# A graph layer on one core: smaller first loads, finer waits, six banks and a later copy ahead of the edge loop

### Which function is being tuned?

```python
ei = jnp.concatenate([x[src], edge_attr], axis=-1)
core = jnp.maximum(ei @ W1 + b1, 0.0) @ W2 + b2
gate = jax.nn.sigmoid(ei @ Wg + bg)
msg = gate * core
agg = jax.ops.segment_sum(msg, dst, num_segments=x.shape[0])
out = agg + x
mu = jnp.mean(out, axis=-1, keepdims=True)
var = jnp.var(out, axis=-1, keepdims=True)
out = (out - mu) * jax.lax.rsqrt(var + EPS) * gamma + beta
...
x = _layernorm(x + out)
```

### What does the change do?

The first piece of x is two tiles (on ScalarE's queue), the second five, the others seven as before. ScalarE rounds the first piece ahead of the table's weights, and weights are rounded and split in two halves, with a wait for each part ahead of the first tile's products. TensorE does 20 products of a constant tile before them. The table's tiles rotate through six banks and no longer through two. The copy of x into the sums moves from SyncE's queue, between the stores, to ScalarE's queue behind the last tile's bias. Six buffers hold window sums, and not two; the additions into the sums begin 12 groups later, and every fourth time two are made until the delay is made up; ScalarE's loop body is three times as long for that.

```diff
@@ -45,8 +45,16 @@
 SUM_ROWS = -(-(N + WIN) // P) * P
 NT = -(-N // P)
 XC = 7
-XCHUNKS = NT // XC
+XTILES = [(0, 2), (2, XC)] + [(t, t + XC) for t in range(XC, NT, XC)]
+XCHUNKS = len(XTILES)
 XN = XC * P
+TB = 6
+SUM_PARTS = -(-N // XN)
+WARM = 20
+NW = 6
+TURN = NW // 2
+OPEN = 4
+LATE = RING + 5 + (NW - 2) * QPG
 NR = 3
 NS = 8
 TS = NS
...
@@ -73,6 +81,7 @@
         ps_h = ps_hb[:].rearrange("p a (c e) -> p a c e", c=2)
         ps_g = ps_gb[:].rearrange("p a (t f) -> p (a t) f", t=2)
         ps_c = ps_cb[:].rearrange("p a (t f) -> p (a t) f", t=2)
+        ps_tab = [b[:, i, :] for b in (ps_hb, ps_gb, ps_cb) for i in range(2)]
         ps_sum = ps_sb[:, 0, 0:H]
         ps_misc = ps_mb[:, 0, :]
...
@@ -124,7 +133,7 @@
         m_hi = sb("m_hi", [P, TPQ, H], F32R)
         m_lo = sb("m_lo", [P, TPQ, H], F32R)
         sel = sb("sel", [P, 2, TPQ, WIN], F32R)
-        win_sum = sb("win_sum", [P, 2, H])
+        win_sum = sb("win_sum", [P, NW, H])
         zero_rows = sb("zero_rows", [P, H])
...
@@ -250,8 +262,13 @@
             sp.dma_start(wtab_raw[:, :, 0:H], w1[0:H, :].rearrange("(c p) f -> p c f", c=2)).then_inc(wtab_loaded, 16)
             sp.dma_start(wtab_raw[:, :, H:], wg[0:H, :].rearrange("(c p) f -> p c f", c=2)).then_inc(wtab_loaded, 16)
-            sp.dma_start(x_raw[:, 0], xT_v[:, :, 0:XN]).then_inc(x_loaded[0], 16)
-            sp.dma_start(x_raw[:, 1], xT_v[:, :, XN:2 * XN]).then_inc(x_loaded[1], 16)
+
+            def load_xT(c):
+
+                at, n = XTILES[c][0] * P, x_cols(c)
+                sp.dma_start(x_raw[:, c % 2, :, 0:n], xT_v[:, :, at:at + n]).then_inc(x_loaded[c % 2], 16)
+
+            load_xT(1)
             for k in range(2):
                 sp.dma_start(we_raw[k * DE:(k + 1) * DE, 0:H], w1[H:H + DE, :]).then_inc(weights_loaded, 16)
                 sp.dma_start(we_raw[k * DE:(k + 1) * DE, H:], wg[H:H + DE, :]).then_inc(weights_loaded, 16)
...
@@ -274,28 +291,17 @@
             for t in range(TPQ):
                 sp.dma_start(b2_b[:, t, :], b2[None, :].to_broadcast([P, H])).then_inc(consts_loaded, 16)
-            def sum_start(c):
-
-                rows = slice(c * XN, min(N, (c + 1) * XN))
-                sp.dma_start(node_sum[rows, :], x[rows, :]).then_inc(node_sum_set, 16)
-
-            sum_start(0)
-
             sp.wait_ge(consts_set, 1)
             sp.dma_start(node_sum[N:N + P, :], zero_rows[:]).then_inc(node_sum_set, 16)
             sp.dma_start(node_sum[N + P:SUM_ROWS, :], zero_rows[0:SUM_ROWS - N - P, :]).then_inc(node_sum_set, 16)
             for t in range(NT):
-                c, tt = t // XC, t % XC
-                if tt == 2 and c + 2 < XCHUNKS:
-                    n = min(XN, N - (c + 2) * XN)
-
-                    sp.wait_ge(x_lo_done, c + 1)
-                    sp.dma_start(x_raw[:, c % 2, :, 0:n],
-                                 xT_v[:, :, (c + 2) * XN:(c + 2) * XN + n]).then_inc(x_loaded[c % 2], 16)
-                if tt == 5 and c + 1 < XCHUNKS:
-                    sum_start(c + 1)
+                for c in range(2, XCHUNKS):
+                    if t == max(1, XTILES[c - 2][1] - XC + 2):
+
+                        sp.wait_ge(x_lo_done, c - 1)
+                        load_xT(c)
                 m = min(P, N - t * P)
                 sp.wait_ge(table_biased, t + 1)
                 sp.dma_start(node_table[t * P:t * P + m, :], tab_out[0:m, t % TS, :]).then_inc(table_stored[t % TS], 16)
...
@@ -363,21 +369,27 @@
         @block.scalar
         def _(act):
+            act.dma_start(x_raw[:, 0, :, 0:x_cols(0)], xT_v[:, :, 0:x_cols(0)]).then_inc(x_loaded[0], 16)
             act.dma_start(bias_tab[:, 0:H], b1[None, :].to_broadcast([P, H])).then_inc(bias_loaded, 16)
             act.dma_start(bias_tab[:, H:], bg[None, :].to_broadcast([P, H])).then_inc(bias_loaded, 16)
-            act.wait_ge(wtab_loaded, 16 * 2)
-            nc.scalar.activation(wtab_hi[:], wtab_raw[:], ACT.Copy).then_inc(w_hi_done, 1)
-
-
-            for c in range(XCHUNKS):
-                n = min(XN, N - c * XN)
+            def x_high(c):
+                n = x_cols(c)
                 act.wait_ge(x_loaded[c % 2], 16 * (c // 2 + 1))
                 if c >= 2:
-                    act.wait_ge(table_mm, (c - 1) * XC)
+                    act.wait_ge(table_mm, XTILES[c - 2][1])
                 nc.scalar.activation(x_hi[:, c % 2, :, 0:n], x_raw[:, c % 2, :, 0:n], ACT.Copy).then_inc(x_hi_done, 1)
-                if c == 1:
+
+            x_high(0)
+            act.wait_ge(wtab_loaded, 16 * 2)
+            for k in range(2):
+                nc.scalar.activation(wtab_hi[:, k], wtab_raw[:, k], ACT.Copy).then_inc(w_hi_done, 1)
+
+
+            for c in range(1, XCHUNKS):
+                x_high(c)
+                if c == 2:
                     act.wait_ge(weights_loaded, 16 * W_LOADS)
                     nc.scalar.activation(we_hi[:], we_raw[:], ACT.Copy).then_inc(w_hi_done, 1)
                     nc.scalar.activation(w2_hi[:], w2_raw[:], ACT.Copy).then_inc(w_hi_done, 1)
...
@@ -436,24 +448,28 @@
                     seed_gate(ps, b, i + 1)
-            act.wait_ge(banks_primed, 1)
+            act.wait_ge(table_biased, NT)
+            for c in range(SUM_PARTS):
+                rows = slice(c * XN, min(N, (c + 1) * XN))
+                act.dma_start(node_sum[rows, :], x[rows, :]).then_inc(node_sum_set, 16)
             more = passes(act)
             with act.Fori(0, more + 1) as ps:
                 pass_start(act, ps)
                 seed_gate(ps, 0, 0)
-                for n in range(2 * RING):
-                    act_cycle(ps, n // RING, n % RING, n=n)
-                with act.Fori(2, BLOCKS) as b:
-                    for i in range(RING):
-                        act_cycle(ps, b, i)
+                for n in range(OPEN * RING):
+                    act_cycle(ps, n // RING, n % RING, n // RING, n=n)
+                with act.Fori(0, (BLOCKS - OPEN) // TURN) as turn:
+                    for u in range(TURN):
+                        for i in range(RING):
+                            act_cycle(ps, turn * TURN + (OPEN + u), i, OPEN + u)
                 for i in range(TAIL):
-                    act_cycle(ps, BLOCKS, i, last=i == TAIL - 1)
+                    act_cycle(ps, BLOCKS, i, BLOCKS, last=i == TAIL - 1)
                 q = ps * QUADS + QUADS
                 seed_core(q - 1)
                 msg_high(q - 2)
-                copy_sum(q - 2, ps * WINS + (WINS - 2), WINS % 2)
+                copy_sum(q - 2, ps * WINS + (WINS - 2), (WINS - 2) % NW)
                 msg_high(q - 1)
-                copy_sum(q - 1, ps * WINS + (WINS - 1), (WINS - 1) % 2)
+                copy_sum(q - 1, ps * WINS + (WINS - 1), (WINS - 1) % NW)
             def deviation(norm):
                 def step(c):
...
@@ -484,30 +500,41 @@
-            pe.wait_ge(w_lo_done, 1)
-            for dst_bank in (ps_gb[:, 0, :], ps_gb[:, 1, :], ps_cb[:, 0, :], ps_cb[:, 1, :]):
-                mm = nc.tensor.matmul(dst_bank, wtab_hi[:, 0, 0:P], wtab_hi[:, 1, :], start=True, stop=True)
-            mm.then_inc(banks_primed, 1)
+            pe.wait_ge(consts_set, 2)
+            for _ in range(WARM):
+                nc.tensor.matmul(ps_misc[:, 0:P], ones[:], ones[:], start=True, stop=True)
             for t in range(NT):
-                c, tt = t // XC, t % XC
+                c = next(c for c in range(XCHUNKS) if t < XTILES[c][1])
+                tt = t - XTILES[c][0]
                 m = min(P, N - t * P)
                 if t == STATS_AT[1]:
-                    pe.wait_ge(consts_set, 2)
                     pe.wait_ge(diag_ready, 1)
                     nc.tensor.matmul(ps_misc[:, 0:2 * WINS], ones[0:WINS, :],
                                      grp_diag[:].rearrange("g a b -> g (a b)"), start=True, stop=True).then_inc(stats_spread, 1)
-                if tt == 0:
+                if tt == 0 and t > 0:
                     pe.wait_ge(x_lo_done, c + 1)
-                if t >= 2:
-
-                    pe.wait_ge(table_biased, t - 1)
-                terms = [(a, b, k) for k in range(2) for a, b in ((x_hi, wtab_hi), (x_hi, wtab_lo), (x_lo, wtab_hi))]
-                for i, (a, b, k) in enumerate(terms):
-                    mm = nc.tensor.matmul(ps_hb[0:m, t % 2, :], a[:, c % 2, k, tt * P:tt * P + m], b[:, k, :],
-                                          start=(i == 0), stop=(i == len(terms) - 1))
+                if t >= TB:
+
+                    pe.wait_ge(table_biased, t - TB + 1)
+                for k in range(2):
+                    if t == 0:
+
+                        pe.wait_ge(w_hi_done, k + 1)
+                        pe.wait_ge(x_hi_done, 1)
+                    xs = slice(tt * P, tt * P + m)
+                    nc.tensor.matmul(ps_tab[t % TB][0:m, :], x_hi[:, c % 2, k, xs], wtab_hi[:, k, :], start=k == 0, stop=False)
+                    if t == 0:
+
+                        pe.wait_ge(w_lo_done, k + 1)
```

(52 more changed lines are left out.)

### Where does the old version spend its time?

One profiled execution on the slowest core, in us unless ns is written; L12 is line 12 of the kernel. 1 busy time (PEld: TensorE's weight loads), 2 busy tenths in 40 slices (PEclk: granted clock), 3 DMA queues, 4 the chain that ended last, 5 costly groups with the idle time before them and its releaser, 6 DMA issues.

```text
span 1538.3 us, 37139 instructions
## 1 busy us (share of the span) xinstructions
PE 1396.2 (91%) x13612; PEld 1322.9 (86%) x13612; DVE 1124.7 (73%) x1600; ACT 1124.5 (73%) x1256; POOL 1120.2 (73%) x946
## 2 busy tenths in 40 slices
PE   6959999999999999999999999999999999999200
PEld 4749999999999999999999999999999999999100
DVE  4536777777777777777777777777777777777697
ACT  2117777777777777777777777777777777777366
POOL 1337777777777777777777777777777777775464
PEclk9979999999999999999999999999999999999655
DMA  9967777777777777777777777777777777776363
GB/s 289 338 223 215 206 196 193 194 194 193 194 194 194 194 194 195 193 194 194 198 194 194 196 194 191 192 193 191 191 193 194 193 193 195 192 194 188 99 210 116
DMA packets 125190, 303.43 MB, mean 197 GB/s; under 512 B 18924, under 2 KB 57286, under 8 KB 125045
## 3 DMA queue, kind: packets, MB, share of 16 engines
q0 software_dynamic: 76640, 227.34, 54.9%
q1 hardware_dynamic: 48229, 75.48, 16.3%
q10 hardware_dynamic: 288, 0.26, 0.1%
HBM read 274.48 MB, written 34.93 MB: 201 GB/s over the span
## 4 chain that ended last, share of the span: by engine, by line
PE 90%; DVE 6%; DMA 2%; ACT 1%; issue 0%; POOL 0%; SPq 0%; ACTq 0%; POOLq 0%; DVEq 0%
PE ps_cb L557 41%; PE ps_sb L571 14%; PE ps_hb L537 12%; PE ps_gb L546 10%; PE ps_hb L522 9%; PE ps_hb L509 4%; DVE n_bn L755 2%; DVE n_nm L783 2%; DVE n_sum L793 1%; DMA x_raw<-in_xT 1%; DMA node_sum<-win_sum,sum_idx 0%; DMA node_table<-n_sum 0%; DVE n_mv L765 0%; ACT n_sum L474 0%; DMA gat<-node_table,src_idx 0%
## 5 line engine op out<-in xcount | busy, mean ns | idle before, releaser
L817 POOL DMA_INDIRECT gat<-node_table,src_idx x832 | 921.8, 1108 | 273.7 <-issue 255.4
L557 PE MATMUL ps_cb<-w_hi,h_hi 128*128 128x256 f32 x1664 | 491.3, 295 | 1.5 <-ACT ps_cb L396 1.3
L557 PE MATMUL ps_cb<-w_hi,h_lo 128*128 128x256 f32 x1664 | 469.4, 282 | 0.0
L557 PE MATMUL ps_cb<-w_lo,h_hi 128*128 128x256 f32 x1664 | 469.1, 282 | 0.0
L693 DVE SCALAR_TENSOR_TENSOR h_lo<-ps_hb,h_hi 128x1024 fp32r<-128x1024 f32 x208 | 254.8, 1225 | 250.0 <-ACT h_hi L422 250.0
L396 ACT ACTIVATE ps_cb<-b_b 128x1024 f32<-128x1024 f32 x208 | 214.3, 1030 | 206.5 <-DVE msg L663 206.5
L557 PEld LDWEIGHTS ps_cb<-w_hi,h_hi 128*128 128x128 f32 x1664 | 313.4, 188 | 29.7 <-ACT ps_cb L396 1.9
L663 DVE TENSOR_TENSOR msg<-ps_cb,gate 128x1024 f32<-128x1024 f32 x208 | 254.7, 1225 | 85.3 <-PE ps_cb L557 85.1
L557 PEld LDWEIGHTS ps_cb<-w_lo,h_hi 128*128 128x128 f32 x1664 | 313.5, 188 | 0.0
L557 PEld LDWEIGHTS ps_cb<-w_hi,h_lo 128*128 128x128 f32 x1664 | 313.4, 188 | 0.0
L667 DVE TENSOR_TENSOR m_lo<-msg,m_hi 128x1024 fp32r<-128x1024 f32 x208 | 253.7, 1220 | 2.1 <-ACT m_hi L403 2.1
(11 more groups left out here) (73 smaller groups left out, 2009.9 us busy)
## 6 DMA issues: line engine op xcount, KB each, us to landing
ea_raw<-in_eaT SPq DMA_DIRECT2D x138, 192.0 KB
gat<-node_table,src_idx POOLq DMA_INDIRECT x832
node_table<-n_sum SPq DMA_DIRECT2D x48, 256.0 KB, 6.7
n_x<-in_x SPq DMA_DIRECT2D x16, 384.0 KB, 4.7
n_sum<-node_sum SPq DMA_DIRECT2D x16, 384.0 KB, 3.5
out<-n_sum SPq DMA_DIRECT2D x16, 384.0 KB, 2.5
x_raw<-in_xT SPq DMA_DIRECT2D x6, 896.0 KB, 10.0
node_sum<-in_x SPq DMA_DIRECT2D x6, 896.0 KB
```

Source lines behind the costliest of these rows:

```text
L557: mm = nc.tensor.matmul(ps_c[:, t, :], a[:, p, t // 2, c, (t % 2) * P:(t % 2 + 1) * P], b[:, c, :], start=False, stop=(t % 2 == 1 and n == ...
L817: nc.gpsimd.indirect_dma_start(gat[:, i, t, :], None, node_table, bass.IndirectOffsetOnAxis(ap=src_idx[:, col:col + 1], axis=0)).then_inc( ...
```

### How long did it take before?

| what | value |
|---|---|
| time, median of 3 | 1538.94 us (1538.13 to 1542.47) |
| profiled execution | 1540.61 us |
| its span | 1538.3 us |
| mean granted clock of TensorE | 0.958 |
| busy: TensorE / VectorE / ScalarE / GpSimd | 1396.2 / 1124.7 / 1124.5 / 1120.2 us |
| chain that ended last | PE 90%, DVE 6%, DMA 2%, ACT 1% |
| transfer engines over the span | mean 197 GB/s |

### What was predicted before the run?

The loop was taken as TensorE-bound and hardly touched, so gains lay in the 108.78 us ahead: table 4 us earlier, the 17.1 us stretch behind it 17 to 18. Sum about 3.5 us less, 1535.5 us, range 1528 to 1545.

### Did it help?

Change in run time: +1.2%.

| kernel | median | range | ratio to before (95% interval) |
|---|---|---|---|
| before | 1540.95 us | 1538.13 to 1542.47, 5 runs | |
| changed | 1558.45 us | 1557.02 to 1559.43, 5 runs | 1.0117 (1.0103 to 1.0131) |

The changed kernel is 17.5 us slower. Its profiled span is 1556.6 us against 1538.3 us.

The account below looks back on a forecast made before the run.

Parts of the forecast that it names:

- the stores would gain from emptier queues: Table's last stores: with the copy starting at the last tile, they gain from emptier queues; no separate size given.
- the gathers would lose about as much: Loop's first gathers: they lose to the copy of x beside them; no separate size given.
- the 17.1 us from the last table product to the loop's first would become 17 to 18: Between table and loop: the stretch from last table product to first loop product goes from 17.1 us to 17 to 18.
- its slower side: Copy goes ahead of last stores and first gathers: loop's first product near 116 us, time about 1546 us; slower, chance 0.16.
- The table would end 4 us earlier, at 87.5 us: Table stage ahead of the loop: ends near 87.5 us instead of 91.65 us, 4 us earlier.
- The first product was put near 9.5 us: Table's start: smaller load and split weights let the first product begin near 9.5 us, where it was 15.17 us.
- The gap behind VectorE's window statistics: TensorE in the table stage: idle from 31.8 to 40.54 us; six banks cover 8.3 us, nearly all of it.
- tile 7, was put near 29.5 us: Table stage: third piece of x, its load behind SyncE's constant loads, now needed from tile 7, which comes near 29.5 us.
- The 42 tiles from there on: Table stage after tile 7: 42 tiles of 1.38 us each follow, so the table ends near 87.5 us.
- The 20 warm-up products would shorten the first ones: Table's start on TensorE: the warm-up shortens the first products a little; no separate size given.
- The loop is hardly touched: The loop: bound by TensorE and hardly touched by the change, so the gain is what the 108.78 us ahead lose.

### Why was the prediction wrong?

The forecast was 1535.5 us (1528 to 1545), 3.5 us faster; measured were 1558.45 us, 17.5 us slower.

**Main cause: the late copy of x holds up the table's last store.** The loop's gathers wait for that store. It takes 24.27 us beside the copy and 7.37 us without. Moving the copy alone in the kernel before gave 1558.52 us, all of the loss. In the changed kernel, putting the copy alone back between the table's stores gave 1545.95 us, and moving it further, behind the first six groups of the loop, gave 1542.22 us. The forecast said that the stores would gain from emptier queues, that the gathers would lose about as much, and that the 17.1 us from the last table product to the loop's first would become 17 to 18. They became 33.7 us. This is the step that failed, in two ways.

First, for the last store there was no queueing to be gained from. In four kernels with no copy beside it, it took 7.36 or 7.37 us, whether the copies had filled the engines in the table stage (as in the kernel before) or not. The other stores did gain, from 6.7 us in the median over the table stage to 2.4, but the loop does not wait for them in the end. From 60 us on they landed in 2.1 us in the median in the changed kernel, so the 7.4 us are the last store's own. It has 106 rows where the others have 128. That this is the reason is argued and not shown: no run gives it 128. The Trainium skill, "DMA: Bandwidth & Descriptors", section "Why a DMA increments its semaphore by 16 and not by 1", says that a transfer is spread over the largest number of engines up to 16 that divides its slowest dimension on both sides; for 106 rows that makes 2. The trace agrees in kind: in the kernel with the copy in the loop the transfer engines moved only 16 to 49 GB/s in many slices of an eighth of a microsecond while this store was under way. No row names the engines.

Second, a share of the bandwidth was the wrong measure. The copy goes in packets of 28.6 KB, the store's rows are 2 KB. From 100 to 110 us of the changed kernel SyncE's queue got 156 packets through and the copy 109, so by count it was not held back, but by bytes it was 0.16 MB against 3.50 MB. With the copy cut into 512-byte runs the gathers could start at 102.99 us instead of 120.14, though ScalarE then also issued the copy more slowly. The Trainium skill, "DMA: Bandwidth & Descriptors", section "Queues, rings and completion order", says that each engine takes turns between queues packet by packet; the counts of 156 and 109 fit that. So a store with many small rows loses nearly the whole length of a copy with large pieces: 16.9 us were added, and 6.40 MB at the 366 GB/s of that stretch take 17.5 us, an estimate. The forecast did name this outcome, the copy going ahead of the last store and the first gathers, as its slower side, at 1546 us and with little weight. That price was too low: it put the loop's first product near 116 us and it came at 127.8, 6.6 us of it since the table ended later than the 87.5 us that it stood on, and 5.2 us since the stretch behind the table took 33.7 us and not 28.5.

**The table would end 4 us earlier, at 87.5 us: it ended 2.5 us later than before, at 94.12.** Four terms of that sum:

- The first product was put near 9.5 us. It came at 8.29 us, a little better, 6.9 us earlier than before.
- The gap behind VectorE's window statistics was counted as 8.7 us idle (31.8 to 40.54), nearly all of it to be gained. This was a misreading. The chain of waits runs through VectorE there, but TensorE's own waits show that it went on with the tiles it was allowed. The chain has 60 products ahead of that stretch and 210 behind it, of 294, so 24 were made inside it. Waits of TensorE before (us in total, times, longest):

```profile
PE ps_hb L509 <- DVE n_sum L653: 2.9, 2, 2.0
```

It was idle for 2.9 us, not 8.7. The six banks did remove these 2.9 us: none of TensorE's waits in the changed kernel is for the table's bias.
- The first product that needs the third piece of x, tile 7, was put near 29.5 us. It came at 32.84. The direction was right, the third piece binds, but its low part was ready 3.3 us later than put. The load took 8.69 us from its issue even without the copy. The changed kernel waits 8.3 us here and 3.5 us for the second piece at tile 2, a wait the forecast did not count: 11.8 us idle against 2.9.
- The 42 tiles from there on were put at 1.38 us each, 58.0 us. They took 61.3 us, 1.46 each. The 1.38 came from 51.1 us over 37 tiles, and it was 35 (the 210 products), also 1.46 each. At the full granted clock a tile took 1.40 us; the rest is mostly the ten products behind the 8.3 us wait, 2.1 us slower together (the granted clock was 0.64 from 30 to 40 us).

Against the forecast, the last two terms are the 6.6 us by which the table ended later than 87.5 us. Against the kernel before, start 6.9 us earlier, 8.9 us more idle time and 0.5 us of the rest make the 2.5 us. With only the third piece's load pulled ahead of the constants, the last store began 7.4 us earlier and the kernel took 1550.5 us, still with the late copy.

**The 20 warm-up products would shorten the first ones: they did, for two tiles.** The timeline of the changed kernel, with the wait for the second piece between the two pairs:

```profile
9.07 0.40 PE L528 MATMUL ps_hb<-wtab_hi,x_hi 128*128 128x512 f32 x1
9.30 0.39 PE L532 MATMUL ps_hb<-wtab_lo,x_hi 128*128 128x512 f32 x1
...
15.88 0.63 PE L536 MATMUL ps_gb<-wtab_hi,x_lo 128*128 128x512 f32 x1
16.31 0.63 PE L528 MATMUL ps_gb<-wtab_hi,x_hi 128*128 128x512 f32 x1
```

```profile
8.00:10.00 2.00, 2.00 (x12) 1.69 (x12) 0.75 (x2) 0.00 (x0) 0.00 (x0) 1.00 1.03 230
...
15.00:20.00 5.00, 5.00 (x12) 3.98 (x13) 0.69 (x1) 0.00 (x0) 0.00 (x0) 0.50 0.80 199
```

The starts are 0.23 us apart at first, at a granted clock of 1.00 (2.4 GHz), and 0.43 us apart after 3.5 us of idle time, at 0.50 (1.2 GHz), for twelve products. The wait took back what the warm-up had given.

**The loop is hardly touched: right.** Later additions, six window sums and ScalarE's longer body leave it at 1428.8 us from its first product to the end of the span, against 1429.5.

### What carries over to other kernels?

Work moved "out of the way" of a busy stage must not land on the last transfer that opens the next stage: look at which small transfer the next stage waits for, and start a bulk copy only once a ring of prefetched work covers it. Here the same copy costs 15.5 us less six groups later. And when the chain of waits runs through another engine, read the bound engine's own waits before counting that stretch as its idle time.

### What was not expected of the hardware?

- A store of 106 rows of 2 KB took 7.36 to 7.37 us alone, where stores of 128 rows took 2.1 us in the median, late in the changed kernel's table stage.
- Between a queue with packets of 28.6 KB and one with packets of about 1 KB, the second moved 0.16 MB while the first moved 3.50 MB, from 100 to 110 us of the changed kernel. It did not matter whether the small transfers were stores of another queue (24.27 us for 7.37) or the loop's gathers (19.65 us for 3.78).
- Cutting the copy into 512-byte runs, 14 transfers, kept ScalarE issuing for 48.0 us; the seven large ones took 4.55 us.
